# B rows of a selective scan fetched as DMA broadcasts from DRAM instead of matmul broadcasts from bf16 parts

## What was changed

C and B rows of a sequence, 32 rows, now go to DRAM in one DMA, and each B row comes back through its own four-deep ring of buffers, as the C rows do. The broadcast matmuls, the bf16 parts and the work that makes them are gone; `inject` reads the B row and dt*x, both in SBUF, and still writes PSUM. The layer norms use `square` in place of `rstd`, and the columns of the projection are laid out anew.

```diff
@@ sync: DMA issue
             def rows_out(b):
                 sp.wait_ge(s_statread, use["proj", b, 1] + 1)
-                sp.dma_start(crows[b], proj[NSTATE:2 * NSTATE, :]).then_inc(s_cout, 16)
+                sp.dma_start(rows[b], proj[0:2 * NSTATE, :]).then_inc(s_rowsout, 16)
+            def b_row(k):
+                b, n = divmod(k, NSTATE)
+                if n == 0:
+                    sp.wait_ge(s_rowsout, 16 * (b + 1))
+                if k >= ROWS:
+                    sp.wait_ge(s_inject, k - ROWS + 1)
+                sp.dma_start(brow[:, k % ROWS, :], rows[b, n, :].partition_broadcast(D)).then_inc(s_brow[k % ROWS], 16)
...
             rows_out(0)
+            b_row(0)
             for k in states:
...
-                row_in(k)
+                if k + 1 in states:
+                    b_row(k + 1)
+                c_row(k)
@@ tensor
-            def b_rows(k):
...
-                    pe.wait_ge(s_parts, 2 * (b + 1))
-                if k >= 2:
-                    pe.wait_ge(s_state, k - 1)
-                for h in range(HALVES):
-                    mm = nc.tensor.matmul(p_b[:, k % 2, half[h]], select[:, n, :], parts[:, b % 2, half[h]],
-                                          start=True, stop=True)
...
@@ scalar
-                nc.scalar.copy(parts[:, b % 2, :], proj[0:96, :]).then_inc(s_hi, 1)
...
-                nc.scalar.copy(mid[:, :], rest[:, :]).then_inc(s_mid, 1)
@@ gpsimd
-                nc.gpsimd.tensor_tensor(rest[:, :], proj[0:96, :], parts[:, b % 2, :], ALU.subtract).then_inc(s_rest, 1)
...
-                nc.gpsimd.tensor_copy(parts[32:64, b % 2, :], mid[32:64, :]).then_inc(s_parts, 1)
...
-                nc.gpsimd.tensor_tensor(parts[64:96, b % 2, :], rest[64:96, :], mid[64:96, :], ALU.subtract).then_inc(s_parts, 1)
@@ vector
             def inject(k):
                 b, n = divmod(k, NSTATE)
-                dve.wait_ge(s_b, k + 1)
+                dve.wait_ge(s_brow[k % ROWS], 16 * (k // ROWS + 1))
                 if n == 0:
                     dve.wait_ge(s_dtx, b + 1)
-                nc.vector.tensor_tensor(p_b[:, k % 2, :], p_b[:, k % 2, :], dtx[:, b % 2, :], ALU.mult).then_inc(s_inject, 1)
+                if k >= 2:
+                    dve.wait_ge(s_state, k - 1)
+                nc.vector.tensor_tensor(p_b[:, k % 2, :], brow[:, k % ROWS, :], dtx[:, b % 2, :], ALU.mult).then_inc(s_inject, 1)
```

More of the change, by code:

```diff
@@ L175 @@
 FIRST_SLOT = 5 - NSTATE
-CROWS = 4
+ROWS = 4
 FFN_MM = 4 * KT + 4 * KT * KT + 2 * KT
@@ L206, in scan_ffn @@
 def scan_ffn(nc, X, w, scratch):
-    crows = scratch["crows"]
+    rows = scratch["rows"]
     with ExitStack() as ctx:
@@ L213, in scan_ffn @@
         win, wdt, bdt = sb("win", [D, D]), sb("wdt", [D, D]), sb("bdt", [D, 1])
-        select = sb("select", [96, NSTATE, D], BF16)
         alog, negA = sb("alog", [D, NSTATE]), sb("negA", [D, NSTATE])
@@ L220, in scan_ffn @@
         proj = sb("proj", [D, S])
-        parts = sb("parts", [96, 2, S], BF16)
-        rest, mid = sb("rest", [96, S]), sb("mid", [96, S], BF16)
         zb, soft = sb("zb", [D, S]), sb("soft", [D, S])
@@ L225, in scan_ffn @@
         decay = sb("decay", [D, 8, S])
-        crow = sb("crow", [D, CROWS, S])
+        brow, crow = sb("brow", [D, ROWS, S]), sb("crow", [D, ROWS, S])
         state, read = sb("state", [D, 2, S]), sb("read", [D, 2, S])
-        centred, square, rstd = sb("centred", [D, S]), sb("square", [D, S]), sb("rstd", [D, S])
+        centred, square = sb("centred", [D, S]), sb("square", [D, S])
         gate, act0 = sb("gate", [128, 2, KT, T]), sb("act0", [128, 2, KT, T])
@@ L235, in scan_ffn @@
         s_stat, s_statread = sem("a_stat"), sem("a_statread")
-        s_hi, s_rest, s_mid, s_parts = sem("a_hi"), sem("a_rest"), sem("a_mid"), sem("a_parts")
         s_soft, s_dt, s_dtx, s_decay = sem("a_soft"), sem("a_dt"), sem("a_dtx"), sem("a_decay")
-        s_cout = sem("a_cout")
-        s_crow = [sem(f"a_crow{i}") for i in range(CROWS)]
-        s_b, s_inject, s_state, s_read, s_added = (sem("a_" + n) for n in ("b", "inject", "state", "read", "added"))
+        s_rowsout = sem("a_rowsout")
+        s_brow, s_crow = ([sem(f"a_{n}row{i}") for i in range(ROWS)] for n in "bc")
+        s_inject, s_state, s_read, s_added = (sem("a_" + n) for n in ("inject", "state", "read", "added"))
         s_square, s_log, s_rstd, s_norm = sem("a_square"), sem("a_log"), sem("a_rstd"), sem("a_norm")
@@ L255, in _ @@
             for dst, at in ((win[:, :], w["win"][:, :]), (wdt[:, :], w["wdt"][:, :]), (bdt[:, :], w["b_dt"][:, :]),
-                            (alog[:, :], w["A_log"][:, :]), (mean_w[:, :], w["mean_w"][:, :]),
-                            (select[:, :, :].bitcast(U16), w["select"][:, :, :])):
+                            (alog[:, :], w["A_log"][:, :]), (mean_w[:, :], w["mean_w"][:, :])):
                 sp.dma_start(dst, at).then_inc(s_w, 16)
@@ L267, in rows_out, with c_row @@
                 sp.wait_ge(s_statread, use["proj", b, 1] + 1)
-                sp.dma_start(crows[b], proj[NSTATE:2 * NSTATE, :]).then_inc(s_cout, 16)
-            def row_in(k):
+                sp.dma_start(rows[b], proj[0:2 * NSTATE, :]).then_inc(s_rowsout, 16)
+            def b_row(k):
                 b, n = divmod(k, NSTATE)
                 if n == 0:
[L273 to L276, removed]
+                    sp.wait_ge(s_rowsout, 16 * (b + 1))
+                if k >= ROWS:
+                    sp.wait_ge(s_inject, k - ROWS + 1)
+                sp.dma_start(brow[:, k % ROWS, :], rows[b, n, :].partition_broadcast(D)).then_inc(s_brow[k % ROWS], 16)
+            def c_row(k):
+                b, n = divmod(k, NSTATE)
+                if k >= ROWS:
+                    sp.wait_ge(s_read, k - ROWS + 1)
+                sp.dma_start(crow[:, k % ROWS, :], rows[b, NSTATE + n, :].partition_broadcast(D)).then_inc(s_crow[k % ROWS], 16)
             rows_out(0)
+            b_row(0)
             for k in states:
-                if k % NSTATE == 8 + CROWS and k // NSTATE + 1 < B:
+                if k % NSTATE == 8 + ROWS and k // NSTATE + 1 < B:
                     rows_out(k // NSTATE + 1)
-                row_in(k)
+                if k + 1 in states:
+                    b_row(k + 1)
+                c_row(k)
         @block.tensor
         def _(pe):
-            pe.wait_ge(s_w, 96)
+            pe.wait_ge(s_w, 80)
             pe.wait_ge(s_x0, 16)
-            def b_rows(k):
-                b, n = divmod(k, NSTATE)
-                if n == 0:
-                    pe.wait_ge(s_parts, 2 * (b + 1))
-                if k >= 2:
-                    pe.wait_ge(s_state, k - 1)
-                for h in range(HALVES):
-                    mm = nc.tensor.matmul(p_b[:, k % 2, half[h]], select[:, n, :], parts[:, b % 2, half[h]],
-                                          start=True, stop=True)
-                mm.then_inc(s_b, 1)
             def statistic(what, b, h):
@@ L401, in _ @@
                 t, s = divmod(g, NSTATE)
-                if g + 1 in states:
-                    b_rows(g + 1)
                 feed_forward(g)
@@ L414, in _ @@
             nc.scalar.preload_act_table_set(LN_EXP)
-            act.wait_ge(s_w, 96)
+            act.wait_ge(s_w, 80)
             nc.scalar.activation(alog[:, :], alog[:, :], ACT.Exp).then_inc(s_ea, 1)
@@ L422, in project @@
                 if b and h == 0:
-                    act.wait_ge(s_cout, 16 * b)
-                    act.wait_ge(s_rest, b)
+                    act.wait_ge(s_rowsout, 16 * b)
                     act.wait_ge(s_statread, use["z", b - 1, 1] + 1)
                 nc.scalar.copy(proj[:, half[h]], p_stat[:, :]).then_inc(s_statread, 1)
[L428 to L431, removed]
-                nc.scalar.copy(parts[:, b % 2, :], proj[0:96, :]).then_inc(s_hi, 1)
[L434 to L437, removed]
-                nc.scalar.copy(mid[:, :], rest[:, :]).then_inc(s_mid, 1)
             def softplus(b):
@@ L468, in factor @@
                 act.wait_ge(s_statread, use[which + "var", b, 1] + 1)
-                nc.scalar.activation(rstd[:, :], rstd[:, :], ACT.Ln).then_inc(s_log, 1)
+                nc.scalar.activation(square[:, :], square[:, :], ACT.Ln).then_inc(s_log, 1)
                 act.wait_ge(s_log, norm[which, b] + 1)
-                nc.scalar.activation(rstd[:, :], rstd[:, :], ACT.Exp, scale=-0.5).then_inc(s_rstd, 1)
+                nc.scalar.activation(square[:, :], square[:, :], ACT.Exp, scale=-0.5).then_inc(s_rstd, 1)
             def feed_forward(g):
@@ L511, in _ @@
                     project(t + 1, s - 6)
[L512 to L515, removed]
                 if s in (11, 12) and n2:
@@ L533, in _ @@
             pool.wait_ge(s_pad, 1)
[L535 to L539, removed]
-                nc.gpsimd.tensor_tensor(rest[:, :], proj[0:96, :], parts[:, b % 2, :], ALU.subtract).then_inc(s_rest, 1)
-            def lower_parts(b):
-                pool.wait_ge(s_mid, b + 1)
-                pool.wait_ge(s_dtx, b + 1)
```

(23 more changed lines are left out.)

## The program it belongs to

```python
xp = x @ W_xproj                      # [8, 1024, 16 + 16 + 64]
Bm = xp[..., :16]
Cm = xp[..., 16:32]
dt = softplus(xp[..., 32:] @ W_dt + b_dt)
A = -exp(A_log)
A_bar = exp(A[None, None] * dt[:, :, None, :])
Bu = Bm[:, :, :, None] * dt[:, :, None, :] * x[:, :, None, :]
h = A_t * h + Bu_t                    # for every token t
y = einsum('bsn,sbnd->bsd', Cm, h_all)
x = layernorm(x + y)
x = layernorm(x + ffn(x))             # gated 512, 512, 512, back to 128
...
```

## The kernel as it stood

| What | us |
|---|---|
| median of three runs | 2728.33 |
| profiled execution's own time | 2730.17 |
| its span in the profile | 2728.3 |
| `scan_ffn` up to its last normalize, about | 938 |
| L561 POOL read out, x128: busy; idle before it, of that until a scan ended | 304.9; 133.0, 125.8 |
| L571 POOL add, x128: busy | 303.4 |
| L606 DVE scan, x128: busy, mean | 292.1, 2.282 |
| L599 DVE inject, x128: busy, mean | 155.3, 1.214 |
| L297 PE B broadcast, x256: busy, mean | 88.1, 0.431 |
| C row DMA, 512 KB, x128: median from issue to landing | 3.6 |

### Profiler output for the unedited kernel

One profiled execution on the slowest core, in us unless ns is written; L12 is line 12 of the kernel. 1 busy time (PEld: TensorE's weight loads), 2 busy tenths in 40 slices (PEclk: granted clock), 3 DMA queues, 4 the chain that ended last, 5 costly groups with the idle time before them and its releaser, 6 DMA issues. The chain is left out here.

```text
span 2728.3 us, 26145 instructions
## 1 busy us (share of the span) xinstructions
PE 2153.0 (79%) x7591; PEld 1290.8 (47%) x7592; DVE 1767.0 (65%) x2841; ACT 821.3 (30%) x1084; POOL 934.5 (34%) x540
## 2 busy tenths in 40 slices
PE   3289999999999689888888449999789874889810
PEld 0033434434444244444444249999655543468810
DVE  5676676676662135999999978888655535534434
ACT  4354565555544222222222000000023251212213
POOL 5987877877870100000000000000023300620055
PEclk9999999999999879999999755555588875899965
DMA  5222222222210010222222212222311020149932
GB/s 198 94 93 86 85 77 88 85 78 86 85 54 0 26 45 26 70 70 70 69 70 69 62 58 81 92 83 81 67 16 23 8 94 17 46 153 281 283 91 77
DMA packets 224110, 220.71 MB, mean 81 GB/s; under 512 B 112834, under 2 KB 181314, under 8 KB 223906
## 3 DMA queue, kind: packets, MB, share of 16 engines
q1 hardware_dynamic: 204578, 200.94, 24.4%
q0 software_dynamic: 5632, 12.59, 1.5%
q10 hardware_dynamic: 13824, 6.30, 0.8%
HBM read 156.34 MB, written 50.86 MB: 76 GB/s over the span
## 5 line engine op out<-in xcount | busy, mean ns | idle before, releaser
L561 POOL TENSOR_TENSOR read<-state,crow 128x1024 f32<-128x1024 f32 x128 | 304.9, 2382 | 133.0 <-DVE state L606 125.8
L606 DVE TENSOR_TENSOR_SCAN state<-decay,p_b 128x1024 f32<-128x1024 f32 x128 | 292.1, 2282 | 35.4 <-POOL read L561 28.1
L571 POOL TENSOR_TENSOR X<-X,read 128x1024 f32<-128x1024 f32 x128 | 303.4, 2370 | 0.1
L795 PE MATMUL p_fir<-vs,diag 128*128 128x512 f32 x480 | 222.3, 623 | 88.5 <-DVE acc L1003 88.5
L358 PE MATMUL p_ffn<-act,h 128*128 128x512 f32 x512 | 232.2, 603 | 0.0
L374 PE MATMUL p_ffn<-gate,h 128*128 128x512 f32 x512 | 227.8, 592 | 0.0
L795 PEld LDWEIGHTS p_fir<-vs,diag 128*128 128x128 f32 x480 | 95.4, 200 | 213.4 <-issue 119.8
L991 DVE TENSOR_TENSOR prod<-umat,rmat 128x1 f32<-128x1 f32 (+30 forms) x248 | 183.8, 741 | 8.3
L810 PE MATMUL p_zc<-X,wconv 128*128 (+1 forms) x384 | 170.8, 605 | 21.4 <-DVE wconv L932 21.4
L599 DVE TENSOR_TENSOR p_b<-p_b,dtx 128x1024 f32<-128x1024 f32 x128 | 155.3, 1214 | 14.9 <-PE p_b L297 14.9
L297 PE MATMUL p_b<-parts,select 96*128 96x512 bf16 x256 | 88.1, 431 | 89.8 <-DVE state L606 78.1
(11 more groups left out here) (240 smaller groups left out, 3967.2 us busy)
## 6 DMA issues: line engine op xcount, KB each, us to landing
crow<-c_scratch SPq DMA_DIRECT2D x128, 512.0 KB, 3.6
wts<-in_experts SPq DMA_DIRECT2D x96, 384.0 KB, 4.2
scan_in<-record_scratch SPq DMA_DIRECT2D x32, 768.0 KB, 4.3
record_scratch<-rec SPq DMA_DIRECT2D x8, 2560.0 KB, 11.7
slot_scratch<-zeros SPq DMA_DIRECT2D x12, 512.0 KB, 4.9
xin<-slot_scratch SPq DMA_DIRECT2D x96, 64.0 KB, 4.0
result_scratch<-ys ACTq DMA_DIRECT2D x96, 64.0 KB, 3.9
V<-vs SPq DMA_DIRECT2D x8, 512.0 KB, 6.8
```

The costliest lines, as they stand in the source:

```text
L561: nc.gpsimd.tensor_tensor(read[:, k % 2, :], state[:, k % 2, :], crow[:, k % CROWS, :], ALU.mult).then_inc(s_read, 1)
L571: nc.gpsimd.tensor_tensor(x, x, read[:, k % 2, :], ALU.add).then_inc(s_added, 1)
L606: nc.vector.tensor_tensor_scan(state[:, k % 2, :], decay[:, k % 8, :], p_b[:, k % 2, :], 0.0, ALU.mult, ALU.add).then_inc(s_state, 1)
L795: mm = nc.tensor.matmul(p_fir[:, h, :], diag[:, j, :], vs[:, e, lo:lo + T], start=(j == 0), stop=(j == PE_TAPS - 1))
```

## Expected

No engine alone limits the scan stage: GpSimd sets the pace back to back, elsewhere waits for VectorE's late scans. Exclusion +65 us, part-making -24, start about 4 less: about +37 us, 2765 us, range 2732 to 2800.

## Timing with the edit

The edit cost 2.0% of the run time.

| | us | ratio to before |
|---|---|---|
| before, median of 4 | 2728.26 (2727.29 to 2729.47) | |
| after, median of 4 | 2783.57 (2783.15 to 2784.92) | 1.0203 (1.0186 to 1.0221) |

The change costs 55 us. In the traces the next stage's first VectorE instruction starts at 937.99 us before and 995.19 us after (+57.2); what follows takes 1790.3 and 1787.9 us. So the whole loss lies in `scan_ffn`.

The account below looks back on a forecast made before the run.

Parts of the forecast that it names:

- Main cause: Scan stage: a VectorE product of two SBUF operands waits for GpSimd's instruction, then holds the next one up; each state pays.
- States in which GpSimd runs back to back: Scan stage: such a state goes from 4.85 to about 5.8 us; some 70 states at 0.8 to 1.1 us.
- the exclusion as a whole: Inject against GpSimd's adds and read-outs in the scan stage: some 70 back-to-back states pay, about +65 us.
- Elsewhere GpSimd's idle time absorbs it: Scan stage, outside back-to-back states: GpSimd's waits for late scans take up the exclusion, so no cost was charged there.
- The first 22 states: Before the feed-forward starts: nearly all run back to back on GpSimd and pay 0.8 to 1.1 us each.
- The gains: GpSimd's part-making, about 3 us a sequence, -24 us; first inject no longer waiting for parts, about 4 us.
- The rival: TensorE, over 90% busy, paces late scans; fewer matmuls save 6 us a sequence beyond exclusion: about 2705 us; faster 0.13.
- The transfers: The new DMA of the rows, 3.6 us, is issued states ahead and hides.

## Afterwards

### Why the direction was right and one term too small

The forecast was slower, 2765 us with a range of 2732 to 2800; the kernel took 2783.57 us, 55 us more where 37 were forecast.

- Main cause, forecast and shown: a VectorE product with both inputs in SBUF and a GpSimd instruction keep each other out. With one of the two inputs copied to PSUM, and with it one injected row in place of two, the kernel took 2703.0 us, 81 us less. With two SBUF inputs put into the kernel before (dt in place of the B row) and nothing else changed, it took 2812.7 us, 84 us more than its 2728.3. The layer norm's last product in the kernel before, with both inputs in SBUF, gave the size in advance: 1.62 instead of 1.23 us, and 3.14 instead of 2.34 us for the read-out behind it. The forecast took that product for the only one of its kind; the VectorE instruction that makes dt also has two SBUF inputs, and took 1.22 to 2.47 us there.
- States in which GpSimd runs back to back, forecast to go from 4.85 to about 5.8 us, went from 4.83 to between 5.58 and 5.85 as a rule.
- Mis-sized: the exclusion as a whole, put at +65 us, measured 81 to 84. The step that failed is that outside the back-to-back states GpSimd's idle time would absorb the exclusion ("Elsewhere GpSimd's idle time absorbs it"). The first 22 states, nearly all back to back, cost 17.5 us (126.4 us from first to 23rd read-out, 108.9 with the operand in PSUM), no more than forecast. But a sequence in mid-stage costs 9.9 us (109.2 against 99.3), where by the forecast only seven back-to-back states were to pay, at 0.8 to 1.1 us each, 5.6 to 7.7 us in all.
- Why the idle time did not absorb it: in some states GpSimd idles because VectorE's scan is late, and there the inject waits for GpSimd's running instruction (2.45 us instead of 1.22), the scan starts later still, and the state gets longer by all of it (8.68 against 7.46 us). Shorter waits were used up in part: before the change GpSimd ran on without a wait (under 0.25 us idle) into 8 or 9 read-outs of a mid-stage sequence, after it into 10 or 11. In sum GpSimd's idle time before read-outs gave little: 133.0 to 123.6 us when the two SBUF inputs alone were put into the kernel before, and in the changed kernel 142.3 us, against 152.8 with the operand in PSUM.
- A small part that the forecast did not have: with the engines waiting for each other TensorE's granted clock fell from 0.99 to 0.92 from 200 to 700 us. In one state of five sequences its slower products hold up a scan, 7.21 us against 6.37 where the same exclusion was put into the kernel before; that is about 4 us (an estimate, 5 x 0.84). Other states were not parted in this way.
- The gains were sized well: 28 us forecast for the part-making and the earlier start, 25 us measured with the exclusion of the inject taken out and eight copies added. The state with most of the part-making went from 10.42 to 6.92 us there. At the start the first read-out of the changed kernel came at 30.84 instead of 34.48 us.
- The rival, that fewer matmuls on TensorE would shorten each sequence by 6 us more than the exclusion costs in it, fell: with the operand in PSUM a sequence in mid-stage became shorter by about 3 us at most (102.3 to 99.3 us between read-outs at 312.11 and 414.36 before, 298.80 and 398.08 there), which the part-making accounts for, where the rival needs the 9.9 us of the exclusion and 6 more. Its sum does not come out either: 6 us in each of eight sequences are 48 us, for 2680 us and not 2705.
- The transfers hid, as forecast: the doubled rows held VectorE up once, by 5.7 us at the start.

### What to carry to other kernels

Before moving an operand of a VectorE product from PSUM to SBUF, look in the trace for a VectorE instruction that already has two SBUF inputs while GpSimd is busy: its spread of durations (1.23 to 1.62 us here) and the GpSimd instruction behind it (3.14 against 2.34 us) give the price per instruction. Charge it on both engines, since whichever is on the path at that moment pays; idle time that comes from the other engine's lateness is a poor reserve (some 10 us of GpSimd's 133 here). Where the product has to stay, one operand in PSUM takes the price away: eight copies of 1.2 us here bought 81 us.

### What was not expected of the hardware

- A wait that lets GpSimd go first is dear. With the inject released by the same scan as GpSimd's read-out, GpSimd started 0.03 us ahead (the median of 65 such pairs), the inject's median went from 2.30 to 3.39 us, and the kernel took 23 us more (2806.9 against 2783.6); part of that can be the inject's own start, about 0.2 us later. The Trainium skill's page "SBUF — State Buffer", section "Who interferes with whom", says that issue order decides who blocks; these two runs agree.
- A blocked VectorE product that has waited for a GpSimd instruction to end goes ahead of the next one, even where GpSimd runs back to back with 0.17 us between instructions: so for all 85 blocked injects of the changed kernel, none over 3.40 us. There is one exception, where issue order did not decide: with the two SBUF inputs put into the kernel before, one inject of 128 sat through a read-out and the add behind it, for 5.44 us.
- TensorE's granted clock fell from 0.99 to 0.92 from 200 to 700 us although TensorE's program was only made shorter. In the trace it waits for the last add of a sequence, and its matmuls after that run slowly at first:

```profile
447.12 2.05 PE L311 MATMUL p_stat<-X,mean_w 128*128 128x512 f32 x2 [8.14 <-POOL X L529]
448.96 7.16 PE L366 MATMUL p_ffn<-gate,h 128*128 128x512 f32 x12
...
461.97 5.31 PE L366 MATMUL p_ffn<-gate,h 128*128 128x512 f32 x12
```

  After 8.14 us of idling twelve matmuls took 7.16 us, and 5.31 us later on; the first two took 2.05 us where such a pair takes 1.02, which is the lower of the two clock levels (the granted clock was 0.50 from 447 to 449 us and 1.00 from 453 on). With one operand in PSUM and the same TensorE program the clock was 0.97, and with the exclusion alone put into the kernel before, broadcasts and all, it fell to 0.95. So the fall was an effect of the waits, which then added some 4 us of its own.
